# New durations in the clock of a scheduling plan, attention and expert layer, eight cores

## What was changed

The speed of TensorE, the durations of the other engines' operations and the place where the hand-over between engines is counted are replaced in the plan's clock. Before, an event was reached 0.25 us (TensorE) or 0.08 us (others) after its operation; now it is reached when the operation ends, and an operation starts at the earliest 0.23 us (TensorE) or 0.13 us (others) after what it waits for. The rules of segment, bank, flush and drain are the same, and so are the instructions of each unit. Repetitions of the same kind of edit are left out below.

```diff
     def pe(self, event, sem, cols, *after):
-        t = max(self.clock["pe"], self.ready(*after)) + cols / 2200
+        t = max(self.clock["pe"], self.ready(*after) + 0.23) + cols / 2380
         self.clock["pe"] = t
-        return self.tell(event, sem, t + 0.25)
+        return self.tell(event, sem, t)

     def on(self, engine, event, sem, cost, *after):
-        t = max(self.clock[engine], self.ready(*after)) + cost
+        t = max(self.clock[engine], self.ready(*after) + 0.13) + cost
         self.clock[engine] = t
-        return self.tell(event, sem, t + 0.08)
+        return self.tell(event, sem, t)
...
     def copies(self, event, act_cost, dve_cost, *after):
         t0 = self.ready(*after)
+        t0 += 0.13
         if max(self.clock["act"], t0) + act_cost < max(self.clock["dve"], t0) + dve_cost:
...
-            self.on("act", ("xT", 0, i), "a_cast", 1.64, ("s_x", i))
+            self.on("act", ("xT", 0, i), "a_cast", 1.8, ("s_x", i))
...
-        self.on("dve", ("qT", n, h), "v_copy", 0.78, ("pe", n), old, ("qP", n, h))
+        self.on("dve", ("qT", n, h), "v_copy", 0.66, ("pe", n), old, ("qP", n, h))
...
-        self.on("act", ("exp", i), "exped", 0.2 + width * 0.00076, self.pr_free[i % 3], ("S", i))
+        self.on("act", ("exp", i), "exped", 0.07 + width * 0.00082, self.pr_free[i % 3], ("S", i))
...
-            self.on("dve", ("mask", i), "masked", 0.34, ("exp", i))
+            self.on("dve", ("mask", i), "masked", 0.20, ("exp", i))
...
-                self.on("dve", ("rc", k, hb), "v_recip", 0.17, ("pv", i))
-                self.on("dve", ("nm", k, hb), "v_norm", 0.45, self.ptn_free[k % 3], ("rc", k, hb))
+                self.on("dve", ("rc", k, hb), "v_recip", 0.08, ("pv", i))
+                self.on("dve", ("nm", k, hb), "v_norm", 0.33, self.ptn_free[k % 3], ("rc", k, hb))
...
-        eng = self.copies(("atT", n, h), 0.62, 0.45, before, ("tp", k))
+        eng = self.copies(("atT", n, h), 0.48, 0.33, before, ("tp", k))
...
-        self.on("dve", ("bn", *tag, half), "v_stat", 0.72, after, first_free)
+        self.on("dve", ("bn", *tag, half), "v_stat", 0.60, after, first_free)
...
-        self.on("dve", ("res", n, t4, half), "v_copy", 0.72, ("x", n, t4), ("wop", n, t4, half))
+        self.on("dve", ("res", n, t4, half), "v_copy", 0.60, ("x", n, t4), ("wop", n, t4, half))
...
-        self.on("pool", ("x2b", n, t4), "p_scale", 1.22, *before, ("p4", *tag))
+        self.on("pool", ("x2b", n, t4), "p_scale", 1.17, *before, ("p4", *tag))
...
-                engs.append(self.copies(("gq", s, c, k, j), 0.62, 0.72, *before, ("gj", s, c, k, j)))
+                engs.append(self.copies(("gq", s, c, k, j), 0.50, 0.60, *before, ("gj", s, c, k, j)))
...
-            self.pe(("ex", s, c, r, part), "mixed", 16 * 36, ("w1", s, c), fr,
+            self.pe(("ex", s, c, r, part), "mixed", 16 * 30, ("w1", s, c), fr,
...
-        eng = self.copies(("rp", s, q, hf, dh), 0.62, 0.72, self.rpn_free[k], ("e2", s, q, hf, dh))
+        eng = self.copies(("rp", s, q, hf, dh), 0.48, 0.60, self.rpn_free[k], ("e2", s, q, hf, dh))
...
-        self.pe(("sc", s, tt, dh), "returned", 512 + 640, ("w_b",), ("pmT", n), self.free[b], ("rpe", s, tt))
-        self.on("dve", ("add", s, tt, dh), "v_copy", 0.72, ("x2f", s, tt), ("sc", s, tt, dh))
+        self.pe(("sc", s, tt, dh), "returned", 1333, ("w_b",), ("pmT", n), self.free[b], ("rpe", s, tt))
+        self.on("dve", ("add", s, tt, dh), "v_copy", 0.60, ("x2f", s, tt), ("sc", s, tt, dh))
```

More of the change, by code:

```diff
@@ L234, in start @@
         for i in range(2):
-            self.on("act", ("xT", 0, i), "a_cast", 1.64, ("s_x", i))
-        self.on("act", ("w_kv",), "a_cast", 1.64, ("s_kv",))
+            self.on("act", ("xT", 0, i), "a_cast", 1.8, ("s_x", i))
+        self.on("act", ("w_kv",), "a_cast", 1.8, ("s_kv",))
         for i in range(4):
-            self.on("act", ("w_q", i), "a_cast", 1.64, ("s_q", i))
+            self.on("act", ("w_q", i), "a_cast", 1.8, ("s_q", i))
     def load_wo(self):
@@ L254, in cast_wo @@
         self.unit("cast_wo", i)
-        self.on("act", ("w_o", i), "a_cast", 1.64, ("s_o", i))
+        self.on("act", ("w_o", i), "a_cast", 1.8, ("s_o", i))
         self.wo_casts += 1
@@ L260, in cast_cb @@
         self.on("pool", ("w_c",), "p_cast", 1.2, ("s_c",))
-        self.on("act", ("w_b",), "a_cast", 0.82, ("s_b",))
+        self.on("act", ("w_b",), "a_cast", 0.93, ("s_b",))
     def unit_q(self, n, h):
@@ L289, in unit_k @@
         self.pe(("kP", n), "projected", 4096, ("xT", n), ("xT", n, 1), ("w_kv",), self.free[b])
-        self.on("dve", ("kT", n), "v_copy", 0.72, ("pe", n), ("kP", n))
+        self.on("dve", ("kT", n), "v_copy", 0.66, ("pe", n), ("kP", n))
         self.free[b] = ("kT", n)
@@ L296, in unit_v @@
         self.pe(("vP", n), "projected", 4096, ("xT", n), ("xT", n, 1), ("w_kv",), self.free[b])
-        self.on("dve", ("vS", n), "v_copy", 0.72, ("vP", n))
+        self.on("dve", ("vS", n), "v_copy", 0.66, ("vP", n))
         self.free[b] = ("vS", n)
@@ L354, in norm_stats @@
     def norm_stats(self, tag, stat, half, after, first_free):
-        self.on("dve", ("bn", *tag, half), "v_stat", 0.72, after, first_free)
+        self.on("dve", ("bn", *tag, half), "v_stat", 0.60, after, first_free)
         if half:
[L358 to L362, removed]
+            self.on("dve", ("ag", *tag), "v_stat", 0.11, ("bn", *tag, 1))
+            self.on("pool", ("p1", *tag), "p_norm", 0.2, ("ag", *tag))
+            self.on("pool", ("p2", *tag), "p_norm", 0.53, ("p1", *tag))
+            self.on("pool", ("p3", *tag), "p_norm", 0.14, ("p2", *tag))
+            self.on("pool", ("p4", *tag), "p_norm", 0.2, ("p3", *tag))
     def unit_wo(self, n, t4, half):
@@ L378, in unit_wo @@
         s, qb = divmod(n, NQB)
-        self.on("pool", ("x2b", n, t4), "p_scale", 1.22, *before, ("p4", *tag))
-        self.on("pool", ("x2", n, t4), "p_scale", 1.22, ("x2b", n, t4))
+        self.on("pool", ("x2b", n, t4), "p_scale", 1.17, *before, ("p4", *tag))
+        self.on("pool", ("x2", n, t4), "p_scale", 1.17, ("x2b", n, t4))
         self.stat_free[t4] = ("x2", n, t4)
@@ L398, in turn @@
             self.pe(("gt", n, c), "gated", 512, fr, ("x2b", n, 3))
-            eng = self.copies(("x2T", n, c), 0.62, 0.45, self.x2T_free[c % 4], ("gt", n, c))
+            eng = self.copies(("x2T", n, c), 0.48, 0.33, self.x2T_free[c % 4], ("gt", n, c))
             self.unit("gate_turn", n, c, b, fr, self.x2T_free[c % 4], eng)
@@ L408, in logits @@
                 self.x2T_free[ci] = ("lg", n, part)
-            self.on("dve", ("lgs", n, part), "v_copy", 0.72, ("pmT", n - 1), ("lg", n, part))
+            self.on("dve", ("lgs", n, part), "v_copy", 0.60, ("pmT", n - 1), ("lg", n, part))
             self.free[b] = ("lgs", n, part)
             if part:
-                self.on("dve", ("gm", n), "v_gate", 0.72, ("lgs", n, 1))
-                self.on("dve", ("pmT", n), "v_gate", 0.72, ("gm", n))
+                self.on("dve", ("gm", n), "v_gate", 0.60, ("lgs", n, 1))
+                self.on("dve", ("pmT", n), "v_gate", 0.60, ("gm", n))
         def perm():
@@ L420, in perm @@
                 before = [("spread", bt - 1)]
-                eng = self.copies(("pm", n), 0.62, 0.45, *before, ("pp", n))
+                eng = self.copies(("pm", n), 0.48, 0.33, *before, ("pp", n))
             else:
@@ L425, in perm @@
                 for t4 in range(4):
-                    self.on("dve", ("pm", n), "v_copy", 0.7, *before, ("pp", n))
+                    self.on("dve", ("pm", n), "v_copy", 0.60, *before, ("pp", n))
             self.free[b] = ("pm", n)
@@ L482, in expert @@
                 for b in range(3):
-                    self.on("act", ("relu_a", s, r, b), "a_relu", 0.63, ("zero", s, r), ("bias", s, r))
-                self.on("dve", ("relu_v", s, r), "v_relu", 0.35, ("zero", s, r), ("bias", s, r))
+                    self.on("act", ("relu_a", s, r, b), "a_relu", 0.55, ("zero", s, r), ("bias", s, r))
+                self.on("dve", ("relu_v", s, r), "v_relu", 0.33, ("zero", s, r), ("bias", s, r))
         rounds = 8 * K
@@ L561, in unit_scatter @@
         else:
-            self.on("pool", ("out", s, tt), "p_scale", 1.22, ("p4", *tag))
+            self.on("pool", ("out", s, tt), "p_scale", 1.17, ("p4", *tag))
             self.dma("pool", ("y", s, tt), f"d_y{k}", 524288, ("out", s, tt))
```

## The program it belongs to

```python
x = L0_attn_x                                   # (32, 2048, 1024) f32
# attention: 8 heads of 128, one shared k and v head
q = (x @ Wq + bq).reshape(Bsz, Tlen, 8, 128)
kv = x @ Wkv + bkv
k, v = kv[..., :128], kv[..., 128:]
q = transpose(q) + pe; k = k + pe
scores = einsum('bhqd,bkd->bhqk', q, k) / sqrt(128), causal
attn = einsum('bhqk,bkd->bhqd', softmax(scores), v)
x = _layernorm(x + attn @ Wo)
# mixture: groups of 32 tokens, 32 experts x 4 sets of width 32
grouped = x.reshape(b, s // 32, 32, d)
logits = einsum('bntd,des->bntes', grouped, Wc) + bc + tie
perm = (logits == max(logits, axis=-3))
permuted = einsum('bntd,bntes->bnesd', grouped, perm)
inner = relu(einsum('bnesd,esdf->bnesf', permuted, W1) + b1)
result_permuted = einsum('bnesf,esdf->bnesd', inner, W2) + b2
result = einsum('bnesd,bntes->bntd', result_permuted, perm)
x = _layernorm(x + result)
```

## The kernel as it stood

| what | before |
|---|---|
| median of 3 runs | 1815.85 us (1814.13 to 1913.59) |
| profiled execution, its own time | 1813.11 us |
| its span, slowest core | 1811.5 us |
| spans of the eight cores | 1785.4 to 1811.5 us |
| TensorE busy | 1550.4 us, 86% |
| VectorE busy | 1121.2 us, 62% |
| ScalarE busy | 997.8 us, 55% |
| GpSimd busy | 508.7 us, 28% |
| chain that ended last | PE 61%, DMA 17%, DVE 10%, ACT 4%, issue 4%, POOL 2% |

### One profiled run, no edit

One profiled execution on the slowest core, in us unless ns is written; L12 is line 12 of the kernel. 1 busy time (PEld: TensorE's weight loads), 2 busy tenths in 40 slices (PEclk: granted clock), 3 DMA queues, 4 the chain that ended last, 5 costly groups with the idle time before them and its releaser, 6 DMA issues.

```text
span 1811.5 us, 37423 instructions; the slowest of 8 cores (1785.4 to 1811.5 us)
## 1 busy us (share of the span) xinstructions
PE 1550.4 (86%) x15296; PEld 838.9 (46%) x15296; DVE 1121.2 (62%) x2288; ACT 997.8 (55%) x1430; POOL 508.7 (28%) x890
## 2 busy tenths in 40 slices
PE   4898999989988999888998999988998999766634
PEld 2465666534645555434554645433553646322200
DVE  1565544687655667986654576876654576766646
ACT  3554557457766636365674736455684847145522
POOL 1144040402103063711303063630403044630012
PEclk9999999999999999999999999989999999888855
DMA  7999992525557699943647599943547589767998
GB/s 203 226 143 142 163 176 54 151 99 163 185 158 255 209 297 288 289 151 97 207 148 228 197 275 317 287 179 118 169 164 221 204 270 325 283 224 242 349 265 342
DMA packets 103563, 383.22 MB, mean 212 GB/s; under 512 B 8976, under 2 KB 28464, under 8 KB 90208
## 3 DMA queue, kind: packets, MB, share of 16 engines
q1 hardware_dynamic: 66688, 282.09, 48.0%
q0 software_dynamic: 34256, 89.31, 22.2%
q10 hardware_dynamic: 2448, 9.44, 1.3%
HBM read 281.19 MB, written 148.90 MB: 237 GB/s over the span
## 4 chain that ended last, share of the span: by engine, by line
PE 61%; DMA 17%; DVE 10%; issue 4%; ACT 4%; POOL 2%; SPq 1%; DVEq 0%; ACTq 0%; POOLq 0%
PE X L1178 12%; PE X L1127 11%; PE S L1165 10%; PE X L1201 9%; PE X L1243 7%; DMA xTb<-xT 4%; PE X L1265 4%; DMA rpl<-rp_scratch 4%; DMA rp_scratch<-rpn 3%; DVE pTn L1341 3%; PE S L1253 2%; PE X L1138 1%; PE X L1223 1%; DMA st_q<-wq 1%; PE X L1150 1%
## 5 line engine op out<-in xcount | busy, mean ns | idle before, releaser
L1501 ACT ACTIVATE pr<-S 128x1024 bf16<-128x1024 f32 (+2 forms) x640 | 564.4, 904 | 337.5 <-PE S L1165 333.4
L1178 PE MATMUL X<-vS,pr 128*128 128x129 bf16 x4352 | 364.8, 221 | 26.5 <-DVE pTn L1341 25.0
L1178 PEld LDWEIGHTS X<-vS,pr 128*128 128x128 bf16 x4352 | 287.7, 98 | 154.3 <-DVE pTn L1341 43.4
L1165 PE MATMUL S<-qT,kT 128*128 128x512 bf16 (+3 forms) x1280 | 341.9, 349 | 4.2 <-ACT pr L1501 2.1
L1553 ACT CAST rpn<-X 128x512 bf16<-128x512 f32 x283 | 164.1, 592 | 144.8 <-PE X L1265 118.4
L1201 PE MATMUL X<-w_o,atT 128*128 128x512 bf16 x992 | 231.0, 381 | 4.9 <-ACT rpn L1553 1.8
L1127 PE MATMUL X<-xTb,w_q 128*128 128x512 bf16 x864 | 208.3, 389 | 10.3 <-DVE atT L1350 7.4
L1535 ACT CAST gq<-X 128x512 bf16<-128x512 f32 x264 | 142.8, 588 | 107.3 <-PE X L1243 75.1
L1425 DVE CAST gq<-X 128x512 bf16<-128x512 f32 x248 | 160.2, 686 | 45.1 <-PE S L1253 21.8
L1305 DVE SCALAR_TENSOR_TENSOR qT<-X,bq_s,pe_s 128x512 bf16<-128x512 f32 x116 | 87.0, 750 | 135.6 <-PE X L1127 135.2
L1265 PE MATMUL X<-w2s,inr 128*128 128x512 bf16 x384 | 136.0, 382 | 23.2 <-ACT rpn L1553 7.2
(11 more groups left out here) (129 smaller groups left out, 1922.5 us busy)
## 6 DMA issues: line engine op xcount, KB each, us to landing
rp_scratch<-rpn SPq DMA_DIRECT2D x64, 1024.0 KB, 6.7
rpe<-rp_scratch SPq DMA_DIRECT2D x56, 1024.0 KB, 11.4
xw<-x SPq DMA_DIRECT2D x64, 512.0 KB, 9.4
w1s<-cw SPq DMA_DIRECT2D x32, 1024.0 KB, 5.7
x_scratch<-xw POOLq DMA_DIRECT2D x60, 512.0 KB, 8.3
x2f<-x_scratch SPq DMA_DIRECT2D x52, 512.0 KB, 7.9
w2s<-cw SPq DMA_DIRECT2D x48, 512.0 KB, 4.5
y<-x2f POOLq DMA_DIRECT2D x48, 512.0 KB, 9.3
```

Of the source, the lines that this page charges most:

```text
L1165: i = hold(e.matmul(S[sl][:, col: col + w], kT[slot][:, (kc % 4) * 128: (kc % 4) * 128 + 128], qT[(8 * n + h) % 9][:, q0: 512], start=True ...
L1178: i = hold(e.matmul(PV[sub // 2][:, c0: c0 + 129], pr[step % 3][:, col + sub * 128 - q0: col + sub * 128 - q0 + 128], vS[slot][:, (kc % 4) ...
L1501: hold(e.activation(out=pr[step % 3][:, 0: width], in_=S[step % 2][:, 0: width], func=AF.Exp, bias=-CSHIFT, scale=SCALE), last).then_inc(s ...
```

## A guess before measuring

The prediction took TensorE to bound the kernel where the change acts; a quarter of 38.7 us of its waits for vector work was won, the rest unchanged: 1815.85 - 10 = about 1806 us, range 1780 to 1828.

## Timing with the edit

The kernel now needs 0.58% more time.

| what | before | after |
|---|---|---|
| median of 6 runs each | 1820.64 us | 1827.89 us (1822.22 to 1831.73) |
| ratio, 95% interval | | 1.0058 (1.004 to 1.0075) |
| profiled execution, its own time | 1813.11 us | 1827.88 us |
| its span, slowest core | 1811.5 us (core 4) | 1826.3 us (core 1) |
| median span of the two dies' cores | 1801.4, 1795.4 us | 1815.9, 1812.8 us |

The kernel became slower by 0.6%.

What follows compares the result with a forecast made beforehand.

Steps and rivals of the forecast that it cites:

- the rest as unchanged: Whole kernel: everything beyond the quarter of 38.7 us won from TensorE's waits for vector work was given no change.
- DMA only in the last stretch: 1640 to 1811 us: 83.7 us idle at clock 0.67, order nearly fixed and following DMA, so given nothing.
- a quarter of three waits of TensorE: Middle stretches: normalised heads 22.5 us, permutation mask 9.0, ScalarE's second-expert-layer copies 7.2; of 38.7 us, about 10 won.
- The rival named in the prediction: TensorE's 69 normalised-head waits of 0.33 us triple as units are picked too soon: plus 45 us, 1861 us; slower-by-over-2% chance 0.08.
- few copies would change sides: Copies on ScalarE or VectorE: planned engine difference goes only from 0.10 to 0.12 us, measured 0.094, so few switch engine.

## Looking back

### Why the prediction was wrong

The forecast was 1806 us, a gain of 10 us; measured were 1827.89 us against 1820.64, slower by 0.58% (0.4 to 0.75). That this still lies inside the stated range of 1780 to 1828 us is luck: the direction was wrong. The main cause is one exchange on the queue of SyncE, the engine that issues these loads, in order: the load of the position table for block 3 moved ahead of the loads of x for block 1. With that issue moved back, and nothing else, the changed kernel took 1.0009 times the time of before (0.9978 to 1.004); with the same issue moved ahead in the kernel before, and nothing else, that kernel took 1.0072 times its time (1.0042 to 1.0102).

- The prediction said that the change alters the order of the units and the engine of some copies, took 10 us off TensorE's waits and counted "the rest as unchanged". That step failed: the plan also decides the order in which SyncE issues transfers, and the sum had no term for it. The term was 16.7 us in block 2 (80.3 us before, 97.0 after, median over cores). A queue that is served in order holds back, behind an issue that waits, all that follow: x loads that had gone out from 117.9 us went out at 144, behind an entry that waited for VectorE (with the entry moved back, from 128.75 us, so some 15 of these 26 us are its doing). On the slowest core TensorE then stood still for 4.5 and 6.7 us, until the sum that needs this x was made, and the granted clock was 0.66 from 180 to 200 us where it had been 1.00. The clock's records there are at half from 183.0 to 189.9 and from 193.3 to 203.5 us, and for about 10 us of that TensorE worked; by an estimate from these records the half clock cost some 5 us, and with the stops that is nearly all that this core lost in block 2 (79.5 us before, 96.8 after).
- The step's root was that the diff rescales one side of a comparison. The plan issues a transfer when its clock passes an event; the engines' clock became faster (last q of block 2, which frees the position table, at 134.6 us instead of 147.1) and the transfers' clock did not (first stored tile of block 0, which frees the buffer for x, lands at 139.6 us in both). The diff shows new durations for the engines and none for the transfers, and the page showed DMA with 17% of the chain that ended last. The prediction spoke of DMA only in the last stretch.
- A second step failed too: a quarter of three waits of TensorE, about 10 us, was to be won. With the issue moved back the time was that of before, so no gain came. On core 1 the waits for the normalised heads, for ScalarE's copies of the second expert layer and for the permutation mask were, over the whole span, 24.2 + 24.9 + 18.6 = 67.7 us before and 29.2 + 18.4 + 15.7 = 63.3 us after, and with the issue moved back 30.9 + 19.9 + 14.9 = 65.7 us. Truer durations moved these waits about among themselves; the 2 to 4 us that they fell are not to be seen in the time. Why truer durations win nothing here stays open. With the issue moved back and the hand-over counted as before besides, the median core was 6.5 us ahead of before at the end of the first expert stage and 6.3 us behind at the end of the second, in one trace each, and no run tested what is lost between.
- The rival named in the prediction, that the hand-over counted at the start of an operation makes the choice take units too soon and triples the 69 waits for normalised heads, had the direction of the result but not its mechanism. These waits, for VectorE's division of the finished heads, rose only from 24.2 to 29.2 us. With the issue moved back and the hand-over counted as before, in the time at which an event is reached, they were 25.4 us instead of 30.9, and the time was 1.0016 of before (0.9991 to 1.0042), no faster than without.
- That few copies would change sides held: of the copies of the second expert layer out of the PSUM banks named X, ScalarE made 294 where it had made 283 and VectorE 154 where it had made 165, at 592 and 686 ns as before.

### What to carry to other kernels

When a schedule is made from several clocks, correct them together: one that is rescaled alone can reorder what is compared across them, and a queue that is served in order can turn a wrong exchange into a stall (here 16.7 us in one block). Read such a change by the order of every queue, the transfers' too, before counting waits of the busiest engine; comparing the issues of the two traces line by line found the cause here. An exchange suspected on one queue is tested both ways, put back in the new kernel and made in the old.

### What the runs showed of the hardware

- From 140 to 200 us, while GpSimd's queue also moves the casts of the weights between DRAM tensors, the DMA engines of core 1 in the kernel before are full (share 0.98 to 1.10 in stretches of 20 us) at only 129 to 194 GB/s; in its last stretch, on core 4, 304 GB/s pass at a share of 0.89. That the casts are the reason was not tested. A late issue was not caught up by a quick transfer: one x load of 0.5 MB stood in the chain of the kernel after for 38.8 us.
- TensorE's clock fell with its stops: with those of 4.5 and 6.7 us in the kernel after, the granted clock was 0.66 in the mean of 180 to 200 us, and the clock records of all cores, in the five traces, hold only two levels, full and half (2.4 and 1.2 GHz). The Trainium skill, "TensorE: Matmul & The Clock Gate", Part 1, says that the gate grants just these two, half rate after idleness; this trace agrees, and so does that of the kernel before with the position table's issue moved ahead, where 8 matmuls took 3.60 us right after a stop of 16.4 us and 1.89 us a little later.
- The Trainium skill, "TensorE: Matmul & The Clock Gate", section "Seeing it yourself", speaks of a third level of 13/16 once three cores of a die run dense matmuls. No run here shows it: with all eight cores at work the granted clock of core 1 was 1.00 from 140 to 180 us, before and after.
